# One core, five stages: ScalarE, TensorE and bank order of a first layer, and a last feed-forward placed inside an expert stage

### What does this kernel compute?

```python
h = tokens(x, itok)                       # table rows, relu, linear
h = h + phasor_attention(layernorm(h))    # gelu and tanh encoders, phases,
                                          # cos and sin, causal sums, layernorm, linear
h = h + experts_a(layernorm(h))           # top 2 of 8, gelu, hidden 256
h = h + linear_attention_x4(layernorm(h)) # four layers: softmax(q), softmax(k),
                                          # context, x = x + out; x = x + gelu feed-forward
h = h + experts_b(layernorm(h))           # top 2 of 8, relu, hidden 256
```

### What was edited?

It changes two places.

First layer: ScalarE's list puts the first two groups' sines together, loads the table sets by explicit instructions ahead of their use (a Gelu set, and a set loaded for Silu for the sines), and moves the third and fourth groups' gelus. TensorE's list moves `xt(0, 3)`, `scores(1)`, `encode1(3)`, `values(2)` and both first `retrieve`s. VectorE reads `values(1)` ahead of the first mask. All banks of this part are assigned anew. The first expert stage waits for banks 6 and 7 only behind its first `up`.

Second place: beats 17 and 18 are gone. The feed-forward of job 15 (`tail_rows`, `tail_up`, `tail_down`, `tail_back` and their partners on ScalarE and VectorE) runs at steps 0 to 5 of the second expert stage, in own tiles (`HdT`, `YtT`, free parts of `Ph`), as does `turn_weights(1, 0)`. `layernorm(5, 0)` comes directly behind beat 15 on VectorE. The second pair's transposes, gate and weights are each placed six steps later.

```diff
@@ -86,30 +86,30 @@
...
+    put("enc1", (0, 0, 2), (0, 1, 4), (1, 0, 5), (1, 1, 0))
+    quarters("enc2", 0, 3, 7, 1, 2)
+    put("xt", (0, 2, 4))
+    quarters("enc2", 1, 5, 3, 0, 1)
+    put("xt", (0, 3, 6))
+    put("v0", (0, 7), (1, 2))
     put("enc1", (2, 0, 4), (2, 1, 6))
...
+    quarters("score", 0, 5, 0, 3, 1)
+    quarters("score", 1, 7, 2, 5, 0)
+    quarters("enc2", 2, 3, 4, 1, 6)
+    put("enc1", (3, 0, 5), (3, 1, 0))
+    put("v0", (2, 3))
+    put("ret", (0, 7), (1, 2))
+    quarters("enc2", 3, 1, 6, 4, 5)
+    put("o0", (0, 0), (1, 7))
+    put("xt", (1, 0, 2), (1, 1, 1))
+    quarters("score", 2, 4, 6, 5, 2)
+    put("v0", (3, 1))
+    put("ret", (2, 3))
+    quarters("score", 3, 2, 4, 5, 6)
+    put("xm", (0, 0, 7), (0, 1, 0))
     put("gate", (0, 0, 7))
-    put("xe", (0, 0, 1), (0, 1, 6))
-    plan.at["before experts", 0] = list(plan.count)
+    put("xe", (0, 0, 0), (0, 1, 3))
+    plan.at["before downs", 0] = list(plan.count)
...
     beside(("at", 0, (batch[-1] - 9) // E))
     put("at", (0, 3, 3))
     put("xm", (1, 0, 5), (1, 1, 6))
-    put("gate", (1, 0, 5))
-    put("ct", (1, 0, 6), (1, 1, 7))
-    plan.at["before experts", 1] = list(plan.count)
+    put("gate", (1, 0, 6))
+    plan.at["before downs", 1] = list(plan.count)
     ups(1, BATCHES[0])
+    beside(("tail", "xf"))
     for i, batch in enumerate(BATCHES):
         ups(1, BATCHES[i + 1] if batch[-1] < STEPS - 1 else ())
+        if batch[-1] == 0:
+    beside(("ct", 1, 0), ("ct", 1, 1))
         if batch[-1] == 1:
+    beside(("tail", "up", 0), ("tail", "up", 1))
+    beside(("tail", "up", 2), ("tail", "up", 3))
+        if batch[-1] == 3:
+    beside(("tail", "down"))
+        if batch[-1] == 5:
+    beside(("tail", "yt"))
+        if batch[-1] == 7:
     beside(("xm", 1, 2), ("xm", 1, 3))
-        if batch[-1] == 3:
+        if batch[-1] == 9:
     beside(("gate", 1, 1))
-        if batch[-1] == 7:
+        if batch[-1] == 13:
     beside(("ct", 1, 2), ("ct", 1, 3))
         if batch[-1] in (9, 17, 25):
     beside(("at", 1, (batch[-1] - 9) // E))
...
+        HdT = Ph[:, 2, :].rearrange("p (c h n) -> p c h n", c=2, h=2)
+        YtT = Ph[:, 3, 0:GC]
...
+    ac.preload_act_table(ACT.Gelu)
...
@@ -720,16 +732,19 @@
     tanhs(0)
     xt_out(0, 2)
     tanhs(1)
+    xt_out(0, 3)
+    ac.preload_act_table(ACT.Silu)
     sines(0)
-    xt_out(0, 3)
+    sines(1)
+    ac.preload_act_table(ACT.Gelu)
     gelus(2)
-    sines(1)
     tanhs(2)
+    gelus(3)
     scale_weights(range(0, 4))
     retrieved(0)
+    retrieved(1)
+    ac.preload_act_table(ACT.Silu)
     sines(2)
-    retrieved(1)
-    gelus(3)
     tanhs(3)
     xt_out(1, 0)
     xt_out(1, 1)
...
-        if feed and t == JOBS + 1:
-            tanh_gap(1, 0)
...
@@ -838,20 +851,48 @@
             l1_reused(act, "ctx", now)
             copy_out("kt", now, Kt[:, now.ring, :])
-    for t in range(BEATS):
+    def tail_rows(job):
+        key = ("tail", "xf")
+        full(act, key)
+        read(ac.activation(gsl(XT, job.g), ps(key)[:, :], ACT.Identity, scale=lvecs[:, job.layer, 2:3],
+                           bias=lvecs[:, job.layer, 3:4]), key)
+    def tail_hidden(job):
+        for k in range(4):
+            key = ("tail", "up", k)
+            full(act, key)
+            read(ac.activation(HdT[:, k // 2, k % 2, :], ps(key)[:, :], ACT.Gelu,
+                               bias=lvecs[:, job.layer, 4 + k // 2:5 + k // 2]), key)
+    def tail_out(job):
+        key = ("tail", "down")
+        full(act, key)
+        read(ac.activation(YtT, ps(key)[:, :], ACT.Identity, bias=b2c[:, job.layer:job.layer + 1]), key)
+    for t in range(JOBS + 1):
         beat(t)
-        if t == JOBS:
-            for g in (0, 1):
-                turned_out(1, g)
-    weights_out(1, 0)
+    down_out(Job(JOBS - 2))
+    turned_out(1, 0)
+    turned_out(1, 1)
     for n in range(STEPS):
         hidden(Step(1, n))
+        if n == 0:
+            tail_rows(Job(JOBS - 1))
+        if n == 1:
+            tanh_gap(1, 0)
+            weights_out(1, 0)
         if n == 3:
+            tail_hidden(Job(JOBS - 1))
+        if n == 5:
+            tail_out(Job(JOBS - 1))
+        if n == 9:
             turned_out(1, 2)
             turned_out(1, 3)
-        if n == 7:
+        if n == 13:
             tanh_gap(1, 1)
-        if n == 9:
+        if n == 15:
             weights_out(1, 1)
@@ -1190,9 +1231,9 @@
     phases(0)
     phases(1)
     values(0)
+    values(1)
     dve.wait_ge(consts_ready, 1)
     mask_scores(0)
-    values(1)
     mask_scores(1)
     phases(2)
     values(2)
@@ -1334,9 +1375,15 @@
         ve.tensor_tensor(tiles(Xn, job.g), tiles(Cen, job.g), wide(l1stat[:, 2, w * E:(w + 1) * E], E),
                          ALU.mult).then_inc(normed[w], 1)
+    def tail_fed(job):
+        key = ("tail", "yt")
+        full(dve, key)
+        read(ve.tensor_tensor(gsl(Xs, job.g), gsl(Xs, job.g), ps(key)[:, :], ALU.add), key)
+        taken(dve, key)
     def finished(g):
-        l1_taken(dve, "yt", Job(JOBS - G + g))
...
@@ -1362,10 +1409,6 @@
             scaled(old, 0, old.done)
         if attn:
             scaled(attn, 1, attn.done)
-        if t == JOBS:
-            step.settle()
-            layernorm(5, 0, Hs, Xn)
...
@@ -1379,6 +1422,7 @@
         if feed:
             fed_out(feed)
             if feed.last:
+                l1_taken(dve, "yt", feed)
...
@@ -1387,18 +1431,30 @@
     layernorm(4, 3, Hs, Xs)
     beat(1)
     first_norms(3)
-    for t in range(2, JOBS + 1):
+    for t in range(2, JOBS):
         beat(t)
+    step.settle()
+    layernorm(5, 0, Hs, Xn)
+    fed, tail = Job(JOBS - 2), Job(JOBS - 1)
+    fed_out(fed)
+    attended_out(tail)
+    measure("o", tail, 1, tail.ring)
+    centre(tail, 1, tail.ring, tail.done)
+    l1_taken(dve, "yt", fed)
+    finished(fed.g)
+    scaled(tail, 1, tail.done)
     routed(1, 0)
     route_weights(1, 0)
-    beat(JOBS + 1)
-    step.settle()
-    layernorm(5, 1, Hs, Xn)
     for n in range(STEPS):
         weigh(Step(1, n))
-        if n == 3:
+        if n == 5:
+            tail_fed(tail)
+            finished(tail.g)
+            step.settle()
+            layernorm(5, 1, Hs, Xn)
+        if n == 9:
             routed(1, 1)
-        if n == 5:
+        if n == 11:
             route_weights(1, 1)
         if n == 9:
             mixed(1, 0)
@@ -1606,16 +1662,11 @@
         pe.wait_ge(acc_done, closed(m, g))
         transpose4(("at", m, g), gsl(Acc, g))
-    def experts_in(m):
-        for b in range(8):
-            pe.wait_ge(psum_free[b], use["before experts", m][b])
-        operand_in(m, 0)
-        if m == 0:
-            pe.wait_ge(w1_scaled, E)
-        else:
-            pe.wait_ge(w1m_in[m], 16)
-        pe.wait_ge(w2m_in[m], 16)
+    def experts_in():
+        operand_in(0, 0)
+        pe.wait_ge(w1_scaled, E)
+        pe.wait_ge(w2m_in[0], 16)
     xt(0, 0, Xs)
     xt(0, 1, Xs)
@@ -1625,18 +1676,17 @@
     encode2(0)
     xt(0, 2, Xs)
     encode2(1)
+    xt(0, 3, Xs)
     values(0)
     values(1)
-    xt(0, 3, Xs)
     encode1(2)
     scores(0)
+    scores(1)
     encode2(2)
-    scores(1)
+    encode1(3)
+    values(2)
     retrieve(0)
     retrieve(1)
-    taken(pe, ("xt", 0, 2))
-    values(2)
-    encode1(3)
     encode2(3)
     residual(0)
     residual(1)
@@ -1655,8 +1705,10 @@
     turn_operand(0)
     turn_operand(1)
-    experts_in(0)
+    experts_in()
     up(0, BATCHES[0])
+    for b in (6, 7):
+        pe.wait_ge(psum_free[b], use["before downs", 0][b])
...
@@ -1807,8 +1859,6 @@
...
-        if t == JOBS + 1:
-            gate(1, 0)
...
@@ -1823,35 +1873,80 @@
     pe.wait_ge(down_read, STEPS)
     taken(pe, ("at", 0, 2))
-    for t in range(BEATS):
+    def tail_rows(job):
+        pe.wait_ge(normed[1], job.done)
+        transpose4(("tail", "xf"), gsl(Xn, job.g))
+    def tail_up(job):
+        taken(pe, ("tail", "xf"))
+        for k in range(4):
+            key = ("tail", "up", k)
+            dst = bank_free(key)
+            hs = slice(k % 2 * D, (k % 2 + 1) * D)
+            made(te.matmul(dst[:, :], ff[hs, job.layer, k // 2 * P:(k // 2 + 1) * P], XT[hs, gslice(job.g)],
+                           start=True, stop=True), key)
+    def tail_down(job):
+        for k in range(4):
+            taken(pe, ("tail", "up", k))
+        key = ("tail", "down")
+        dst = bank_free(key)
+        for hc in range(2):
+            for h in range(2):
+                ins = te.matmul(dst[h * D:(h + 1) * D, :], ff[:, job.layer, HID + hc * D:HID + (hc + 1) * D],
+                                HdT[:, hc, h, :], start=(hc == 0), stop=(hc == 1))
+        made(ins, key)
+    def tail_back():
+        taken(pe, ("tail", "down"))
+        transpose4(("tail", "yt"), YtT)
+    for t in range(JOBS + 1):
         beat(t)
-        if t == JOBS:
-            pe.wait_ge(l1_read["xa"], JOBS)
-            pe.wait_ge(l1_read["q"], JOBS)
-            pe.wait_ge(l1_read["v"], JOBS)
-            turn_stream(1, 0)
```

(35 more changed lines are left out.)

20 lines of the change are left out of this document (removed).

### What did one profiled run look like?

One profiled execution on the slowest core, in us unless ns is written; L12 is line 12 of the kernel. 1 busy time (PEld: TensorE's weight loads), 2 busy tenths in 40 slices (PEclk: granted clock), 3 DMA queues, 4 the chain that ended last, 5 costly groups with the idle time before them and its releaser, 6 DMA issues.

```text
span 572.4 us, 8945 instructions
## 1 busy us (share of the span) xinstructions
PE 506.7 (89%) x3126; PEld 266.4 (47%) x3126; DVE 389.4 (68%) x954; ACT 376.8 (66%) x621; POOL 63.6 (11%) x82
## 2 busy tenths in 40 slices
PE   1996898999999997759999999999746999999995
PEld 1554685444433332445566556556433444333331
DVE  5866786876646766578999999999745453344444
ACT  0369735857556663548999999999823767665651
POOL 3000000300000000012422422422200000000000
PEclk9979997999999999779999999999977999999998
DMA  7920020212211222200000000000000312322321
GB/s 203 257 38 1 4 54 0 92 61 74 68 60 63 73 75 70 78 0 2 1 2 2 2 2 1 2 1 1 1 1 1 104 49 75 92 78 75 92 71 40
DMA packets 26300, 28.14 MB, mean 49 GB/s; under 512 B 11184, under 2 KB 16848, under 8 KB 26192
## 3 DMA queue, kind: packets, MB, share of 16 engines
q1 hardware_dynamic: 23952, 26.98, 16.1%
q10 hardware_dynamic: 2304, 0.58, 0.7%
HBM read 26.24 MB, written 1.31 MB: 48 GB/s over the span
## 4 chain that ended last, share of the span: by engine, by line
PE 70%; ACT 11%; DVE 11%; issue 4%; DMA 2%; SPq 1%; POOLq 0%; POOL 0%; DVEq 0%; ACTq 0%
PE banks L1587 20%; PE banks L1599 19%; ACT Hd L806 5%; PE banks L1705 5%; PE banks L1783 4%; PE banks L1726 3%; PE banks L1774 3%; PE banks L1762 3%; PE banks L1423 2%; DMA Ph<-in_itok 2%; PE banks L1739 2%; DVE Mm L1301 1%; PE banks L1558 1%; PE banks L1750 1%; DVE mom L935 1%
## 5 line engine op out<-in xcount | busy, mean ns | idle before, releaser
L712 ACT ACTIVATE Hd<-banks,b1all 128x512 f32<-128x512 f32 x128 | 75.9, 701 | 36.0 <-PE banks L1587 35.9
L712 ACT ACTIVATE Ph<-banks,b1all 128x512 f32<-128x512 f32 x128 | 75.7, 703 | 34.3 <-PE banks L1587 34.3
L1160 DVE SCALAR_TENSOR_TENSOR Tmp<-banks,b2col,Wb 128x512 f32<-128x512 f32 x56 | 42.0, 750 | 79.4 <-PE banks L1599 78.7
L1587 PE MATMUL banks<-Ph,w1m 64*128 64x512 f32 x256 | 61.8, 620 | 1.8 <-DVE route L1126 1.8
L1587 PE MATMUL banks<-XT,w1m 64*128 64x512 f32 x256 | 59.8, 604 | 1.2 <-ACT CT L705 1.2
L1599 PE MATMUL banks<-Hd,w2m 128*64 128x512 f32 x256 | 58.9, 599 | 0.0
L1599 PE MATMUL banks<-Ph,w2m 128*64 128x512 f32 x256 | 58.4, 598 | 0.0
L582 POOL TENSOR_TENSOR l1stat<-l1stat,power 128x8 f32<-128x8 f32 x28 | 45.8, 1637 | 2.3
L806 ACT ACTIVATE Hd<-banks,lvecs 128x512 f32<-128x512 f32 x64 | 38.8, 688 | 9.9 <-PE banks L1774 9.8
L1164 DVE TENSOR_TENSOR Rest<-Rest,Tmp 128x512 f32<-128x512 f32 x56 | 38.8, 692 | 1.9
L1587 PEld LDWEIGHTS banks<-XT,w1m 64*128 64x128 f32 x256 | 25.8, 186 | 30.5 <-issue 27.5
(11 more groups left out here) (212 smaller groups left out, 861.0 us busy)
## 6 DMA issues: line engine op xcount, KB each, us to landing
Wb<-gate_rows SPq DMA_DIRECT2D x128, 128.0 KB, 2.9
Ph<-in_x SPq DMA_DIRECT2D x4, 512.0 KB, 9.1
Ph<-in_itok SPq DMA_DIRECT2D x4, 384.0 KB, 9.8
w1m<-in_w1e SPq DMA_DIRECT2D x1, 1028.0 KB, 18.6
w2m<-in_w2e SPq DMA_DIRECT2D x2, 512.0 KB, 13.9
w1m<-in_w1e SPq DMA_DIRECT2D x1, 1024.0 KB, 5.6
out<-Hs SPq DMA_DIRECT2D x16, 64.0 KB, 1.9
Hd<-in_w1all SPq DMA_DIRECT2D x1, 512.0 KB, 14.9
```

The source lines that it names most:

```text
L712: read(ac.activation(hidden_of(st)[:, k // 2, k % 2, :], ps(key)[:, :], func, bias=b1all[:, st.m, st.e, k // 2:k // 2 + 1]), key)
L1160: ve.scalar_tensor_tensor(dst, bank[st.down_bank][:, :], b2, Wb[:, st.t % RING, :], ALU.add, ALU.mult).then_inc(down_read, 1)
L1587: made(te.matmul(dst[:, :], w1m[hs, st.e, k // 2 * P:(k // 2 + 1) * P], operand[hs, gslice(st.g)], start=True, stop=True), key)
```

### What were the times without the change?

| | us |
|---|---|
| median of 3 runs | 579.86 (576.05 to 580.04) |
| profiled execution, time | 574.12 |
| its span, first to last instruction | 572.4 |
| TensorE matmul busy | 506.7 (89%) |
| VectorE busy | 389.4 (68%) |
| ScalarE busy | 376.8 (66%) |
| mean granted TensorE clock | 0.961 |

### Faster or slower?

New time over old: 0.966, so faster.

| | before | after | ratio, 95% interval |
|---|---|---|---|
| first series, median | 577.95 (573.37 to 580.04, 4 runs) | 557.52 (556.00 to 561.76, 4 runs) | 0.966 [0.9584, 0.9735] |
| second series, median | 574.9 (22 runs) | 558.8 (6 runs) | 0.9722 [0.9694, 0.975] |
| third series, median | 576.32 (11 runs) | 556.44 (6 runs) | 0.9665 [0.9623, 0.9707] |
| profiled execution (first series): time, span | 574.12, 572.4 | 561.76, 560.0 | |

The changed kernel is faster by 16 to 20 us. The medians are of all runs; the ratios leave out single runs that lie over 1.5% above the fastest of their kernel.

A forecast was written before the change was run, and what follows sets the result against it. TensorE was taken as the busiest engine, with ScalarE's queue mattering in part of the first layer. Terms 4.6 + 10.6 = 15.2 us off the 579.86 median gave 564.5 us, range 556.5 to 573.

The forecast's parts named there:

- A: First layer, reordered: first expert product 5.3 us sooner, less 0.7 for a dearer retrieval, worth 4.6 us.
- B: Last group's feed-forward moved into the last expert stage: 13.0 us at full clock, less 2.4 for the clock, worth 10.6.
- up to the second tanhs nothing moves: that stretch is TensorE's: First layer's opening: TensorE sets the time, so the second tanhs still end at 43.8 us.
- third rival: First layer gives back through TensorE waits or low clock before the transposes: A 2 or less, time 569 us; 15%.
- new bank order: First expert stage: the first product needs banks 0 to 3 alone, so its 1.78 us wait for the route goes.
- dearer retrieval: First expert stage: the low-clock stretch keeps its length, so more of the last retrieval falls into it, costing 0.7 us.
- waits for the weights and for layernorm(5, 1): Last expert stage: TensorE waits 1.0 us for the weights and 1.2 us for the layernorm behind VectorE's step 5.
- 0.45 for the scaling: Opening of the last expert stage: TensorE waits 0.45 us behind up 0 for the last group's scaling.
- likeliest case: Opening of the last expert stage: the clock falls once, for 7.4 us, costing 2.4 us net; 50%.
- The second: Rival: clock stays up at the last expert stage's opening, B 13.0 instead of 10.6, sum 17.6, 562.2 us; 25%.
- The fourth: Rival: layernorm inside the last expert stage runs 10 us late, B 0.6, sum 5.2, time 574.7 us; 6%.
- The fifth: Rival: slower, clock low through the expert stage's opening as inserted pieces make TensorE wait, 586 us or more; 4%.

The follow-up runs named there:

- after, second profile: The changed kernel itself, run and profiled again in the second series, nothing altered; span 553.4 us, series median 558.8 us.
- gelu_early: The kernel before plus one instruction, a Gelu table load ahead of the first transposed copy on ScalarE; 573.91 us for 574.9, ratio 0.9985.
- no_preload: The changed kernel without its four explicit table loads in the first layer; 560.96 us beside 556.44 for the changed kernel.
- all_banks: The changed kernel with the first expert product again waiting until all eight banks are read; 564.66 us beside 556.44 for the changed kernel.
- mix_first: The changed kernel with `mixed(1, 0)` put ahead of `routed(1, 1)` on VectorE; 555.03 us, ratio 0.9658 to the kernel before.
- norm_only: The kernel before with only `layernorm(5, 0)` moved ahead of `attended_out(15)` on VectorE; 575.32 us for 574.9, ratio 0.9993.

### Why the prediction came out as it did

The direction, the mechanism of both parts and the range held. The median, 557.5, is 7.0 us under the forecast. About 2 of these belong to the base: the forecast stands on a median of 579.86 for the kernel before, which came out at 577.95 in the first series and at 575 to 576 in the larger ones. Against the measured gains of 20.4, 16.1 and 19.9 us the sum of 15.2 is short by 0.9 to 5.2. Its terms missed in opposite directions: A forecast 4.6, measured 4.2 to 8.9; B forecast 10.6, measured 8.6 (11.3 against a profile of the old order in which the clock falls a second time). The two misses partly cancel, and that is luck.

**Part A, step by step**, in us behind the first transposes of group 0 (forecast moved to that origin by 30.1):

| | before | forecast | after, second profile | after |
|---|---|---|---|---|
| second sine starts | 21.4 | 18.0 | 16.1 | 16.5 |
| normalisation starts | 35.5 | 33.1 | 31.1 | 34.0 |
| attended rows added | 46.3 | 42.9 | 40.9 | 43.8 |
| first expert product | 63.1 | 57.8 | 55.0 | 59.6 |
| `xt(1, 2)` | 80.9 | 76.4 | 72.0 | 76.7 |

- Second sine: 1.9 sooner than forecast. The step that failed is "up to the second tanhs nothing moves: that stretch is TensorE's". ScalarE had been busy without a gap from the load ahead of the first gelu to the end of the first tanhs, and VectorE's phases follow these without one up to the second sine's input. The Gelu load that moves into idle time is off this path. The first phases start 10.4 us behind the first transposes in before and 8.6 in the second profile: 1.3 of these 1.8 us are the load, 0.3 are a shorter low stretch of the clock over the first encoding, and the rest is the first tanhs, 2.44 us for 2.60. gelu_early shows the load alone (1.3 of its 1.5 us), no_preload shows it missed. The row to look at was the load ahead of the first gelu, which the prediction put into idle time and priced at nothing.
- Sine to normalisation: forecast 15.1, measured 15.0 at full clock. In the first profile 17.5: the low clock between 46 and 53 us, 2.5 us. The prediction's third rival named a fall of the clock in the new order, but between the residual products and the transposes; one came close behind that place too in this profile (73 to 77 us), and the larger one stands ahead of the scores, where no rival had it.
- Normalisation to the added rows: forecast 9.8, measured 9.8.
- To the first expert product: forecast 14.9, measured 14.1 (15.8 in the first profile, with the low clock at 73 to 77 us in it). That the new bank order takes the wait out was right; all_banks prices it at 1.4 us, 0.4 under the 1.78 of the sum. The 0.8 is VectorE's: from the added rows to the layernorm it takes 73.54 - 70.46 = 3.1 us in the second profile, for 3.9 before (80.33 - 76.41), the addition and the masks now running on without waits between them. VectorE's rows of after, second profile:

```profile
70.46 1.29 DVE L1142 TENSOR_TENSOR Hs<-banks,rows 128x512 f32<-128x512 f32 x2
71.66 1.96 DVE L1128 TENSOR_TENSOR Sc<-banks,causal 128x384 f32<-128x384 f32 x4
73.54 1.65 DVE L976 BATCH_NORM_STATS2 mom<-Hs 128x6 f32<-128x128 f32 x8
```

- First expert product to `xt(1, 2)`: forecast 18.6, measured 17.0 and 17.1. The 0.7 us for a dearer retrieval was of the wrong sign: the prediction left the low stretch its length of 7.4 us, and in all three profiles of after it is shorter (granted 0.83 in the 10 us around it, 3.4 us of low clock) and over before the retrieval. That two fewer waits stand ahead of it goes with this and was not separated further.

1.9 + 0.1 + 0 + 0.8 + 1.6 = 4.4 us, the whole difference between 76.4 and 72.0.

**Part B.**

- The opening: first expert product 6.7 us behind the feed-down forecast, 7.0 measured.
- The waits for the weights and for layernorm(5, 1): 1.0 and 1.2 forecast, 1.20 and 1.29 measured. The 0.45 for the scaling did not show: the low clock had absorbed it.
- The clock falls once, as in the likeliest case, but only the first of the two `up` was dear: 3.53 and 1.99 for the 3.79 each that were taken from the earlier trace rows. From the first `up` to the end of the second it takes 424.49 - 418.52 = 6.0 us where the sum at full clock has 4.9 (421.9 to 426.8), so the clock's net cost is 1.1 and not 2.4.
- Missing from the sum: 2.43 us for the bank that `mixed(1, 0)` reads. The prediction followed the transposes, the turned weights and the spread of the moved second pair, but not what on VectorE stands behind `routed(1, 1)` once it is at step 9. mix_first shows the term alone: 2.5 us.

13.0 less 1.1 for the clock, 0.3 for the opening, 0.3 for the two waits and 2.4 for the bank is 8.9; measured 8.6.

**The rivals.** The second (clock up at the opening, 17.6 in all) gave nearly the right time for another reason: the clock was low there, and the missing microseconds were in the first layer. The third happened in part in the first profile: A 4.2, not 2. The fourth (a late layernorm) did not: 1.29 us, and by moving it one pair of products later even that goes. The fifth did not.

**The table loads.** The Trainium skill (ScalarE: Activation LUTs, What ACT_TABLE_LOAD costs) names a drain of some 1.38 us beside the load at each switch to another set. The rows of after have the sine at 44.73 behind the load that ends at 44.72, and the gelus at 51.23 behind 51.22: no drain here either.

### What carries over to other kernels?

Before a stretch is given to one engine, read the others' timelines over it for gaps: an engine with none, as ScalarE and then VectorE were here, is the one that is late, and then even an instruction of 1.28 us moved into idle time is worth its whole price. When work is moved to a later step, list what stands behind it on every engine at the new place, bank readers above all: the missed term was a read of 0.68 us behind a routing of 4 us. And a chain that is late in more than one place is not mended by moving one link (norm_only); give it work to run beside. Compare a stretch only with profiles in which the clock falls in the same places: the same old order gave a B of 150.4 and of 153.1.
